# The second product of the gated block moved ahead of the next tile's row work on VectorE

### What is the reference?

```python
def _mx_dequant(t):
    blocks = t.reshape(rows, feat // _BLOCK, _BLOCK)
    max_abs = jnp.max(jnp.abs(blocks), axis=-1)
    scales = jnp.maximum(max_abs / _FP8_MAX, _EPS)
    q = (blocks / scales[..., None]).astype(jnp.float8_e4m3fn).astype(jnp.float32)
    return (q * scales[..., None]).reshape(rows, feat)

def _mx_linear(x2d, w):
    return _mx_dequant(x2d) @ _mx_dequant(w).T
...
gate = _mx_linear(x2d, gate_w)      # 3200 x 512 -> 2048
up = _mx_linear(x2d, up_w)
h = jax.nn.silu(gate) * up
out = _mx_linear(h, down_w)         # 2048 -> 512
...
x = x + jnp.tanh(g_ffn[1]) * _L1_ffn_ref(_layernorm(x, axis=-1), ...)
```

### What does the change do?

In the last stage VectorE calls `gated(t, 0, 1)` before `rows(t + 1, 1 - k)`, not after it. Nothing else changes: the same operations, buffers and waits.

```diff
                     gated(t, 0, 0)
                     if later(t, 2):
                         add(t - 2, k)
+                    gated(t, 0, 1)
                     if not last_of(t, NT):
                         rows(t + 1, 1 - k)
-                    gated(t, 0, 1)
                     quantized(t, 0)
                     gated(t, 1, 0)
                     gated(t, 1, 1)
```

### What did one profiled run look like?

One profiled execution on the slowest core, in us unless ns is written; L12 is line 12 of the kernel. 1 busy time (PEld: TensorE's weight loads), 2 busy tenths in 40 slices (PEclk: granted clock), 3 DMA queues, 4 the chain that ended last, 5 costly groups with the idle time before them and its releaser, 6 DMA issues. The chain is left out here.

```text
span 2293.2 us, 35908 instructions
## 1 busy us (share of the span) xinstructions
PE 1986.6 (87%) x12303; PEld 1114.5 (49%) x12303; DVE 1458.3 (64%) x2430; ACT 572.5 (25%) x1085; POOL 801.6 (35%) x632
## 2 busy tenths in 40 slices
PE   6862898899799992698988999599999999999998
PEld 1221545655477771466666666344444444444443
DVE  8967666774278883354554543277767777777774
ACT  1112122312156661233333333111111111111111
POOL 4545443342023323243443332133333333333332
PEclk9995899999999996799999999799999999999999
DMA  9746242212177773466776665223332332223322
GB/s 276 244 123 236 90 138 83 92 63 70 69 248 250 248 239 103 106 169 155 191 183 146 165 164 128 66 46 71 67 64 59 69 71 67 64 59 69 71 57 55
DMA packets 363336, 282.85 MB, mean 123 GB/s; under 512 B 249766, under 2 KB 274342, under 8 KB 363248
## 3 DMA queue, kind: packets, MB, share of 16 engines
q1 hardware_dynamic: 353104, 260.12, 42.0%
q0 software_dynamic: 10144, 21.53, 3.1%
HBM read 166.68 MB, written 62.70 MB: 100 GB/s over the span
## 5 line engine op out<-in xcount | busy, mean ns | idle before, releaser
L2089 PE MATMUL bank<-gateT,xqT 128*128 128x512 bf16 x1200 | 279.8, 383 | 36.0 <-DMA xqT<-mxb 20.4
L2089 PE MATMUL bank<-upT,xqT 128*128 128x512 bf16 x1200 | 275.5, 379 | 0.0
L2101 PE MATMUL bank<-downT,mhT 128*128 128x512 bf16 x1200 | 269.5, 381 | 6.6 <-DMA mhT<-hb 6.6
L2089 PEld LDWEIGHTS bank<-gateT,xqT 128*128 128x128 bf16 x1200 | 116.4, 99 | 186.6 <-DVE hraw L2041 24.7
L1970 POOL TENSOR_TENSOR hq<-hr,hscale 128x1024 f32<-128x1024 f32 x50 | 95.6, 1912 | 288.5 <-DVE hr L2051 288.5
L2101 PEld LDWEIGHTS bank<-downT,mhT 128*128 128x128 bf16 x1200 | 118.0, 98 | 150.3 <-DMA mhT<-hb 7.1
L2089 PEld LDWEIGHTS bank<-upT,xqT 128*128 128x128 bf16 x1200 | 117.6, 98 | 142.0 <-issue 0.8
L2041 DVE TENSOR_TENSOR hraw<-mact,bank 128x512 f32<-128x512 f32 x100 | 68.3, 683 | 180.5 <-ACT mact L2004 180.5
L1520 POOL TENSOR_TENSOR V<-arow,V 128x512 bf16<-128x512 f32 (+1 forms) x96 | 109.6, 1168 | 197.0 <-ACT V L1576 197.0
L2000 ACT ACTIVATE hb<-hq 128x1024 bf16<-128x1024 f32 x50 | 52.8, 1057 | 439.8 <-POOL hq L1970 439.8
L1752 PE MATMUL bank<-xgT,wT 128*128 128x400 bf16 x768 | 135.5, 339 | 13.1 <-DVE xgT L1650 9.6
(11 more groups left out here) (253 smaller groups left out, 3526.9 us busy)
## 6 DMA issues: line engine op xcount, KB each, us to landing
crow<-in_ctx SPq DMA_DIRECT2D x32, 512.0 KB
arow<-in_ctx SPq DMA_DIRECT2D x32, 512.0 KB, 4.6
gu_raw<-in_L_ffn_w_gate SPq DMA_DIRECT2D x16, 704.0 KB, 4.8
gu_raw<-in_L_ffn_w_up SPq DMA_DIRECT2D x16, 704.0 KB, 6.2
slots_d<-zeros SPq DMA_DIRECT2D x4, 2048.0 KB
xs<-slots_d SPq DMA_DIRECT2D x16, 512.0 KB, 4.1
down_raw<-in_L_ffn_w_down SPq DMA_DIRECT2D x16, 512.0 KB, 4.5
eout_d<-eo SPq DMA_DIRECT2D x32, 256.0 KB, 2.1
```

The source lines that it names most:

```text
L2089: ins = pe.matmul(bank[2 * u + v][:, :], xqT[k][:, a, c, :], w[:, h, c, i0:i0 + D], start=n == 0, stop=n == 11)
L2101: ins = pe.matmul(bank[6 + k][:, :].rearrange("p (r q) -> p r q", r=4), hT[j][:, a, c, :], downT[:, h, 2 * j + c // 4:16:4, c % 4, :], sta ...
```

### How fast was the old version?

| | before |
|---|---|
| time, median of 3 | 2297.39 us (2296.69 to 2306.62) |
| the profiled execution: its time, its span | 2294.88 us, 2293.2 us |
| TensorE busy | 1986.6 us, 87% |
| VectorE busy | 1458.3 us, 64% |
| ScalarE busy | 572.5 us, 25% |
| GpSimd busy | 801.6 us, 35% |

### What was predicted before the run?

The prediction took VectorE's chain, 31.79 us a tile, as the bound. A 0.41 us loss less a 0.11 us gain gave 0.30 us a tile, 7 us over 24 tiles, taken as 5 us: 2302 us, range 2293 to 2309.

### What happened to the run time?

New time over old: 1.0039, so close to no change.

The changed kernel takes 2306.82 us (2298.12 to 2313.02, 20 runs) against 2297.67 us before (2289.78 to 2306.67, 20 runs). The ratio is 1.0039, 95% interval 1.0027 to 1.0050, so it is slower by about 9 us (6 to 11). The profiled execution after has a span of 2296.4 us.

A forecast was written before the change was run, and what follows sets the result against it.

The forecast's parts named there:

- VectorE's chain sets the pace: Last stage: VectorE's chain of operations, with GpSimd and ScalarE steps, repeats a tile every 31.79 us; TensorE only follows.
- VectorE waits there only for ScalarE: Last stage's tile loop: VectorE's only wait is for ScalarE's SiLU, which follows the copy of GpSimd's result.
- TensorE's wait brings nothing to the end: Last stage: TensorE's 0.68 us wait a tile goes, but no VectorE operation is removed, so the end gains nothing.
- the second SiLU is ready: Last stage, each tile: the second product comes about 7 us earlier, and its SiLU is ready by then.
- the reduction closes up by about 0.11 us: Ahead of the quantization: the reduction starts 0.61 us behind the row operation, saving about 0.1 us a tile.
- the overlap costs at a rate: Long product beside GpSimd's remainder: 0.62 us of overlap costs 0.47 us, so 1.16 us costs 0.88 us.
- The net of 0.41 us for the moved overlap: Long product in each tile: meeting all 1.16 us of the remainder costs 0.41 us more than before the change.
- the prediction's sum of 7 us: Last stage: 0.41 us loss less 0.11 us gain is 0.30 us a tile, 7 us over 24 tiles.

### Why the prediction held in its number and failed in several of its steps

The prediction was 2302 us, slightly slower, with 2293 to 2309 as its range; measured were 2306.82 us against 2297.67 us, ratio 1.0039 (1.0027 to 1.0050).

**The main cause.** The change lets the next tile's row work start about 0.6 us later against the quantization of the tile's first half, and with it GpSimd's remainder of the rows (a subtraction of 128x512). VectorE and GpSimd then block each other at a dearer place. Before, the remainder ran first and the long product (128x1024, two SBUF inputs, the first step of the rounding) was held: 1.70 us in place of 1.23 us, a loss of 0.47 us. After, the long product starts 0.18 us ahead of the remainder, which is held and takes 2.06 us; it then holds the mask, the bit operation behind the long product, 1.53 us in place of 0.69 us, a loss of 0.84 us. The mask is on the path that ends last, so a tile loses 0.84 - 0.47 = 0.37 us, about 8 us over 22 tiles. This was shown with the order left alone: a ScalarE copy that only delayed the remainder by 0.7 us made the old order's tile 32.187 us instead of 31.824 us (+0.36 us) and the kernel 1.0034 (1.0021 to 1.0048) times as long. With the remainder cut to 2 columns both orders fell to the same time: 2285.47 us in the old order, 2284.76 us in the new one.

The Trainium skill, SBUF — State Buffer, section Who interferes with whom, states that VectorE and GpSimd share a pair of SBUF ports as an exclusive lock, which one instruction holds to its end while the other fully blocks, and that a VectorE instruction with two SBUF inputs meets it against a GpSimd instruction that reads SBUF, as does one in a mode that uses both ports. The trace agrees: with the 2-column subtraction, 0.195 us of work took 1.09 us, until the long product was over.

**The second cause.** The first tile costs about 4 us more in the new order, whatever the remainder does. The end of the kernel gives back about 2 us.

**That VectorE's chain sets the pace: right.** The stage's tile became longer with TensorE's work unchanged, and 0.48 us shorter when only the remainder was cut. The prediction also said that VectorE waits there only for ScalarE. That was misread: it also waits 1.07 us a tile for GpSimd's part of the layer norm, 24.7 us in 23 waits before and 24.6 us after. As the change leaves this wait alone, the forecast didn't suffer.

**That TensorE's wait brings nothing to the end: right for the 22 tiles in the middle, wrong at the end of the kernel.** The step said that the change takes away TensorE's 0.68 us wait a tile. It moved: TensorE now waits 0.85 us in a tile for the third product, and 23.3 us over 22 waits in place of 15.6 us over 23, of which 6.4 us are one wait in the first tile. At the end of the kernel, where no row work is left, TensorE's lead counts: the stretch from the last tile's add to the end took 37.28 us instead of 39.19 us, and the last SiLU, which had waited 1.32 us for TensorE, no longer did. With the remainder cut to 2 columns the same stretch is 2.12 us shorter in the new order, so the gain doesn't come from the clash. How much of it is TensorE's lead stays open: 0.49 us of the 1.91 us lie in the last down product, and the old order with the delayed remainder was also 1.1 us shorter here.

**That the second SiLU is ready: right from the second tile on, wrong in the first.** There VectorE waits 4.49 us for it, ahead of the row work that had filled this gap. The prediction read a tile from the middle and carried it to all. With the first tile alone in the old order, the kernel took 2301.45 us instead of 2306.82 us, and the trace gives 4.3 us for that piece. This missing term, 4.0 us net, is not much smaller than the 5.4 us that the 22 middle tiles lose together.

**That the reduction closes up by about 0.11 us: right.** The reduction opens the quantization and had waited behind the second product. The old order's tile was 0.12 us longer than the new one's where both met the clash at the mask, and 0.13 us longer where neither met it.

**That the overlap costs at a rate, 0.47 us for 0.62 us, so 0.88 us for 1.16 us of overlap at the long product: wrong in mechanism, near in size by luck.** The net of 0.41 us for the moved overlap was measured as 0.37 us, but by another operation. The long product pays nothing when it starts first; the mask behind it pays. The durations follow one rule: what is held ends its own duration less about 0.15 us after its holder ends. Held long product before: 1815.95 + 1.23 - 0.15 = 1817.03 us, as measured. Held remainder after: 1818.19 + 1.16 - 0.15 = 1819.20 us, as measured. Held mask: 1819.20 + 0.69 - 0.15 = 1819.74 us, measured 1819.75 us. The 0.15 us is read from these cases; over all held instructions of the traces it lies between 0.12 and 0.16 us.

In sum the 22 middle tiles cost 22 x 0.244 = 5.4 us (0.37 for the clash less about 0.12 for closing up), the start 4.0 us, and the end returned 1.9 us. That is 7.6 us with the first piece's 0.1 us, within the measured 6 to 11 us. That the prediction's sum of 7 us came near is in part luck: it had 0.30 us a tile over 24 tiles in place of 0.244 us over 22, and it had neither the 4.0 us at the start nor the 1.9 us at the end. It then took 5 us, away from the measurement.

### What carries over to other kernels?

When a change shifts VectorE's order, follow the GpSimd instructions that its results release, and ask which of the two starts first at each new meeting: here the one that started second waited for the whole instruction, and the held GpSimd instruction then held VectorE's next one, the mask. A step of a tile loop that is free in the middle can still cost in the first tile, where the pipeline isn't filled: read that tile by itself. Cutting the remainder to 2 columns, which leaves out the low part of the rows, took 11 us off the kernel before and 22 us off the changed one, far more than the order itself is worth; a kernel that keeps the low part but makes it elsewhere was not measured.

### What did the hardware show that was not expected?

- A GpSimd subtraction of 2 columns took 1.09 us in place of 0.195 us because it started 0.18 us after a VectorE product with two SBUF inputs.
- The held GpSimd instruction came before VectorE's next one: the mask was next on VectorE at 1818.22 us, 0.03 us after the long product ended, and waited until the remainder ended at 1819.20 us. So a remainder that starts just behind the long product costs VectorE almost its whole duration (0.84 us for 1.16 us of work), while one that started 0.54 us ahead of it cost 0.47 us.
- The mask has one SBUF input and is still held, while the reduction, which also has one, took 1.21 us with GpSimd's 1.05 us scaling (from 1815.28 us) running beside it, and 1.22 us in the last tile, where GpSimd was idle.
- The work of the held VectorE instruction doesn't matter either. In the first tile of the kernel before, the remainder ran from 1496.12 to 1497.28 us and met an operation on 32 columns, which takes 0.18 us elsewhere and took 1.17 us here:

```profile
1496.14 1.17 DVE L95 TENSOR_SCALAR hscale<-hamax 128x32 f32<-128x32 f32 x1
```
